# One product made twice: gate's high part written by VectorE, a second product on GpSimd for its low part

## The chip, the cores and the metric

The program runs on one core of one Trainium2 chip. Its time is in device microseconds, the median of several runs. TensorE, VectorE (DVE in the rows), ScalarE (ACT), GpSimd (POOL) and SyncE (SP, which only issues DMAs) each run their own list of instructions in order and wait for each other by semaphores.

## The reference

A small language-model tower: a token lookup with trained rows added, a Mamba-like mixer, and a feed-forward part with weights rounded to three values. The change lies in the mixer:

```python
h = h + mixer(layernorm(h))            # 4 sequences of 512 tokens, 512 wide
# mixer
z, xc, B, C, dt = split(rms(x) @ in_proj_w.T)         # 48 heads of 64, state 128
xc = silu(conv(xc))                                   # 4 taps
y_t = einsum(h_t, C_t) + D * x_t                      # h_t = exp(A dt) h + B x
y = rms(y, inner_norm_w) * silu(z)
out = y @ out_proj_w.T
```

## The kernel before

The mixer goes through 12 groups of 4 heads. A group has 16 slots (s = 0 to 15) of 128 tokens, four slots to a sequence. All engines run the same loop over groups and slots, written out by hand; each engine's part of slot s works on another age of the data, and semaphores count what is done. `wait(engine, sem, per_group, g, local)` waits until the semaphore stands at `per_group * g + local`. Matrix products that need float32 precision are made in three passes with operands split in a rounded part (`_hi`, fp32r) and the rest (`_lo`).

In slot s the engines do, in their order:

- TensorE: the projection (`p_proj`, 12 matmuls) for four slots ahead, the output product `p_o` of the slot before last (hi x hi, hi x lo, then g_lo x hi), the state products `p_y`, turns of x (`p_xt`, in slots with s % 4 of 2 or 3), and the state update `p_s` (not in s % 4 = 3). The projection of a slot can only begin when VectorE has emptied the bank; in slots with s % 4 = 3 it is L1306 of the slot before that frees it.
- ScalarE: `m_t` (L1075, L1079), `e_last`, `x_dec` (L1091), then `g_hi` (L1097), the squares `sq` (L1100), the emptying of a projection bank, in some slots a piece of the feed-forward weights (L1053) or a weight split (`wi_hi`, L1045).
- VectorE: `gate = y * z` of the slot before (L1284), the finish of x (`conv<-th_x,conv`, L1289, in s % 4 of 2 and 3), three taps (L1302) and a small fix of the first columns (L1306, `conv<-conv,head_in`) in s % 4 of 1 and 2, or `z` in the others, `m_t`, weight splits (`wi_lo`, L1167), the sum of the output `acc` (L1210), `y` (L1337), `c_dec` (L1346, which waits for the DMA of `e_row`), `h_next` (L1353).
- GpSimd: in even slots the squares are added to `y_acc` (L1392, two instructions behind one wait for `sq` of the same slot), then `g_lo = gate - g_hi` (L1401), then `h_dec` (L1421) for the next slot, which waits for VectorE's `h_next`, or in s % 4 = 3 for `c_dec`. In s % 4 = 2 there is no `h_dec`. In the last group it also takes the roots of the mean squares (begin in slot 11, finish in slot 12), adds the residual to `acc` (slots 13 and 14, two each) and takes roots for the feed-forward part (slots 15 and 16).
- SyncE: `cum_row` and `e_row` of the next slots (the latter released by `h_dec`), weights and, at the end, the loads of the feed-forward part.

`gate` and `y` are single buffers, `g_hi` and `g_lo` double ones. `y` may be written again when `sq_done` and `gate_done` say that it has been read.

## Time and profile before

| what | us |
|---|---|
| runs, median of 3 (lowest to highest) | 1560.46 (1558.27 to 1565.81) |
| the profiled execution: its time | 1561.61 |
| its span, first to last instruction | 1559.8 |
| mean granted TensorE clock | 0.965 of full |
| busy: TensorE, VectorE, ScalarE, GpSimd | 1445.0, 1279.3, 1193.3, 614.4 |

The span runs from a first part (lookup, norms, the common projections, to about 150 us) over the mixer's 12 groups (to about 1330 us, some 97 us for a group in the steady part) to the feed-forward part. In the rows an idle time in brackets is that of the engine just before the instruction, with what ended it; an engine can only lose time where such a wait, or a longer instruction, lies on the chain that ends last.

### The profile page before, as it was taken

The page shows a single profiled execution, that of the slowest core. Times are in us where ns is not written, and L with a number is a line of the kernel's source. Part 1 is how long each engine was busy: PE and PEld are TensorE (multiplying, and loading weights), DVE is VectorE, ACT ScalarE, POOL GpSimd, SP SyncE. Part 2 cuts the span into 40 slices and gives each one's busy share as a digit, 9 for nine tenths or more (in the row PEclk, how much of TensorE's full clock was granted, in tenths as well). Part 3 has the DMA queues.
Part 4 walks back from the last instruction along what each step waited for, and adds up shares of the span by engine and source line. Part 5 has one row for each costly group of instructions (what it writes and reads, how often), then busy time and mean ns, then how long its engine had stood idle before and what let it go on. Part 6 is the DMA issues. An engine that isn't in the chain of part 4 may idle for free.

```text
span 1559.8 us, 29208 instructions
## 1 busy us (share of the span) xinstructions
PE 1445.0 (93%) x8726; PEld 1049.8 (67%) x8726; DVE 1279.3 (82%) x2569; ACT 1193.3 (77%) x2923; POOL 614.4 (39%) x887
## 2 busy tenths in 40 slices
PE   6775799999999999999999999999999997679998
PEld 2553677777777777777777777777777775334454
DVE  7433698988988889889898898988989887799885
ACT  2444897787887887878878778788787886577887
POOL 6330123333333333333333333343333335677774
PEclk6886999999999999999999999999999999799999
DMA  4126754444343444443434434344343436400000
GB/s 142 41 88 231 213 167 125 113 125 126 115 131 112 133 120 122 120 125 121 123 119 126 123 116 129 113 129 123 118 126 115 135 110 222 158 8 21 21 28 35
DMA packets 101083, 182.00 MB, mean 117 GB/s; under 512 B 16080, under 2 KB 25296, under 8 KB 99216
## 3 DMA queue, kind: packets, MB, share of 16 engines
q1 hardware_dynamic: 99648, 175.94, 37.5%
q0 software_dynamic: 1280, 4.20, 0.9%
q8 instruction: 72, 1.18, 0.3%
q14 instruction: 83, 0.68, 0.1%
HBM read 164.50 MB, written 15.60 MB: 115 GB/s over the span
## 4 chain that ended last, share of the span: by engine, by line
PE 42%; DVE 24%; DMA 8%; issue 7%; ACT 7%; POOL 4%; DVEq 0%; SPq 0%; ACTq 0%; POOLq 0%
PE p_proj L933 16%; PE p_o L933 8%; DMA e_row<-ecum_scratch 7%; DVE conv L1302 7%; PE p_w L1584 5%; PE p_y L981 3%; PE p_y L983 3%; PE p_out L1599 2%; PE p_s L997 2%; ACT m_t L1075 2%; PE p_xt L991 2%; DVE y L1337 2%; DVE h_next L1353 2%; DVE conv L1289 2%; DVE acc L1210 1%
## 5 line engine op out<-in xcount | busy, mean ns | idle before, releaser
L933 PE MATMUL p_proj<-x_hi,wi_hi 128*128 128x512 f32 x768 | 237.8, 432 | 30.6 <-DVE conv L1306 16.6
L1075 ACT ACTIVATE m_t<-cum_row,cum_col 128x128 f32<-128x128 f32 x764 | 243.0, 391 | 16.8 <-DMA cum_row<-cum_scratch 9.4
L1401 POOL TENSOR_TENSOR g_lo<-gate,g_hi 128x256 fp32r<-128x256 f32 x192 | 148.2, 772 | 221.3 <-issue 97.3
L1302 DVE SCALAR_TENSOR_TENSOR conv<-p_proj,half,conv 128x511 f32<-128x511 f32 (+2 forms) x288 | 214.7, 745 | 8.4 <-ACT conv L1110 1.6
L933 PE MATMUL p_proj<-x_lo,wi_hi 128*128 128x512 f32 x768 | 209.6, 395 | 0.0
L933 PE MATMUL p_proj<-x_hi,wi_lo 128*128 128x512 f32 x768 | 208.2, 393 | 0.0
L1421 POOL TENSOR_TENSOR h_dec<-h_next,e_row 128x256 f32<-128x256 f32 x95 | 79.3, 835 | 274.4 <-DVE h_next L1353 274.4
L933 PEld LDWEIGHTS p_proj<-x_hi,wi_hi 128*128 128x128 f32 x768 | 138.7, 190 | 71.4 <-DVE conv L1306 22.6
L1346 DVE TENSOR_TENSOR c_dec<-e_row,c_t 128x512 f32<-128x512 f32 x190 | 130.4, 686 | 64.9 <-DMA e_row<-ecum_scratch 64.5
L1392 POOL TENSOR_TENSOR y_acc<-y_acc,sq 128x256 f32<-128x256 f32 x178 | 132.1, 742 | 106.0 <-ACT sq L1100 98.1
L933 PEld LDWEIGHTS p_proj<-x_lo,wi_hi 128*128 128x128 f32 x768 | 145.3, 189 | 33.9
L933 PEld LDWEIGHTS p_proj<-x_hi,wi_lo 128*128 128x128 f32 x768 | 144.9, 189 | 31.7
L1319 DVE TENSOR_TENSOR m_t<-m_t,cb 128x512 f32<-128x512 f32 x192 | 137.6, 716 | 23.5 <-ACT e_last L1083 22.1
L1091 ACT ACTIVATE x_dec<-x_tok,e_last 128x64 f32<-128x64 f32 x576 | 151.4, 334 | 0.0
L983 PE MATMUL p_y<-m_t,x_tok 128*64 128x128 f32 x1536 | 149.8, 274 | 0.0
L1584 PE MATMUL p_w<-tern,q_t 128*128 128x512 bf16 x512 | 125.5, 396 | 20.5 <-DVE ff_h L1843 16.8
L1131 ACT ACTIVATE th_x<-conv 128x512 f32<-128x512 f32 x96 | 60.4, 630 | 98.0 <-DVE conv L1306 97.7
L1210 DVE TENSOR_TENSOR acc<-acc,p_o 128x512 f32<-128x512 f32 x178 | 120.7, 678 | 9.5 <-PE p_o L933 9.1
L933 PE MATMUL p_o<-wo_hi,g_hi 128*128 128x512 f32 x384 | 122.6, 400 | 5.4 <-DVE acc L1210 5.1
L1079 ACT ACTIVATE m_t<-m_t 128x512 f32<-128x512 f32 x192 | 121.5, 633 | 6.1
L981 PE MATMUL p_y<-c_dec,h_next 128*64 128x128 f32 x1152 | 119.9, 287 | 4.6 <-DVE h_next L1353 4.6
L933 PE MATMUL p_o<-wo_hi,g_lo 128*128 128x512 f32 x384 | 121.5, 398 | 2.7 <-POOL g_lo L1401 2.7
(233 smaller groups left out, 2941.0 us busy)
## 6 DMA issues: line engine op xcount, KB each, us to landing
cum_row<-cum_scratch SPq DMA_DIRECT2D x191, 256.0 KB, 3.3
e_row<-ecum_scratch SPq DMA_DIRECT2D x190, 256.0 KB, 3.6
stage<-in_w_in SPq DMA_DIRECT2D x48, 256.0 KB, 3.8
acc<-in_w_ffn SPq DMA_DIRECT2D x12, 1024.0 KB, 7.8
stage<-in_w_ffn SPq DMA_DIRECT2D x48, 256.0 KB, 4.5
stage<-in_w_out SPq DMA_DIRECT2D x24, 256.0 KB, 3.4
tern_scratch<-piece SPq DMA_DIRECT2D x46, 128.0 KB, 1.8
tern<-tern_scratch SPq DMA_DIRECT2D x11, 512.0 KB, 12.3
```

The costliest lines, as they stand in the source:

```text
L933: last = pe.matmul(out, w[c], x[c], start=(p == 0 and c == 0 and not begun), stop=(p == len(passes) - 1 and c == len(w) - 1 and not more))
L981: pe.matmul(to, state[:, h, :], c_dec[:, h, :], start=True, stop=False)
L983: last = pe.matmul(to, x_tok[:, i % 2, q, h * HEAD:(h + 1) * HEAD], m_t[:, s % 2, h, :], start=False, stop=True)
L1075: ins = act.activation(m_t[:, (s + 1) % 2, h, :], cum_of(g, s + 1)[:, h, :], ACT.Relu, scale=-1.0, bias=cum_col[:, at, h:h + 1])
L1091: ins = act.activation(x_dec[:, h, :], x_tok[:, i % 2, q, h * HEAD:(h + 1) * HEAD], ACT.Identity, scale=e_last[:, s % 2, h:h + 1])
L1210: dve.tensor_tensor(k["acc"][:, t, :], k["acc"][:, t, :], p_o[:, :], ALU.add).then_inc(acc_done, 1)
L1302: dve.scalar_tensor_tensor(out=cv[:, back:], in0=p_proj[j % 2][:, 0:SEQ - back], scalar=half[:, 6 * j + tap:6 * j + tap + 1], in1=cv[:, ba ...
L1319: dve.tensor_tensor(m_now, m_now, k["cb"][:, (s + 1) % SLOTS, :].unsqueeze(1).to_broadcast([P, GH, P]), ALU.mult).then_inc(m_done, 1)
L1346: dve.tensor_tensor(c_dec[:, :, :], e_of(g, s + 1), k["c_t"][:, at].unsqueeze(1).to_broadcast([P, GH, P]), ALU.mult).then_inc(cdec_done, 1)
L1392: pool.tensor_tensor(k["y_acc"][:, at], k["y_acc"][:, at], parts[j], ALU.add).then_inc(sqa_done, 1)
L1401: pool.tensor_tensor(g_lo[:, (s - 1) % 2, :, :], gate[:, :, :], g_hi[:, (s - 1) % 2, :, :], ALU.subtract).then_inc(glo_done, 1)
L1584: last = pe.matmul(p[n % 2][:, :], q_t[:, t[1] % 2, w * KT + c, :], tern[:, w, at:at + DIM], start=(c == 0), stop=(c == KT - 1))
```

## The change

VectorE's product goes to `g_hi` instead of `gate`; it is rounded as it is written. ScalarE's copy from `gate` to `g_hi` is gone. GpSimd makes the same product once more, unrounded, into `gate`, and subtracts `g_hi` from it. Whoever waited for `gate_done` to know that `y` and `z2` were read now waits for `gate_done` (GpSimd) and `ghi_done` (VectorE).

```diff
@@ SyncE, last group, slot 12
                 wait(sp, gate_done, 16, LAST, 12)
+                wait(sp, ghi_done, 16, LAST, 12)
@@ ScalarE, slot s
                 if exists(g, s - 1):
-                    wait(act, gate_done, 16, g, s)
-                    wait(act, o_done, 16, g, s - 3)
-                    act.activation(g_hi[:, (s - 1) % 2, :, :], gate[:, :, :], ACT.Identity).then_inc(ghi_done, 1)
                     wait(act, y_done, 16, g, s)
@@ ScalarE, z2
                         wait(act, gate_done, 16, g, 4 * (i - 1))
+                        wait(act, ghi_done, 16, g, 4 * (i - 1))
@@ VectorE, head of slot s
                     wait(dve, y_done, 16, g, s)
-                    wait(dve, glo_done, 16, g, s - 1)
+                    wait(dve, o_done, 16, g, s - 3)
                     i, q = (s - 1) // CHUNKS, (s - 1) % CHUNKS
                     wait(dve, z_done, 8, g, x_count(i, GT - 1))
-                    dve.tensor_tensor(gate[:, :, :], y[:, :, :],
-                                      z2[:, i % 2, :, q * P:(q + 1) * P], ALU.mult).then_inc(gate_done, 1)
+                    dve.tensor_tensor(g_hi[:, (s - 1) % 2, :, :], y[:, :, :],
+                                      z2[:, i % 2, :, q * P:(q + 1) * P], ALU.mult).then_inc(ghi_done, 1)
@@ VectorE, ahead of y
                     wait(dve, gate_done, 16, g, s)
+                    wait(dve, ghi_done, 16, g, s)
@@ GpSimd, slot s, behind the sums of squares
                 if exists(g, s - 1):
+                    i, q = (s - 1) // CHUNKS, (s - 1) % CHUNKS
+                    wait(pool, y_done, 16, g, s)
+                    wait(pool, z_done, 8, g, x_count(i, GT - 1))
+                    wait(pool, glo_done, 16, g, s - 1)
+                    pool.tensor_tensor(gate[:, :, :], y[:, :, :],
+                                       z2[:, i % 2, :, q * P:(q + 1) * P], ALU.mult).then_inc(gate_done, 1)
+                    wait(pool, gate_done, 16, g, s)
                     wait(pool, ghi_done, 16, g, s)
```

On GpSimd, in the steady part of the mixer, before: from slot 1 of a sequence to the first slot of the next (names: `sq` squares, `e_row` a decay row).

```order
L1401 TENSOR_TENSOR g_lo<-gate,g_hi 128x256
L1421 TENSOR_TENSOR h_dec<-h_next,e_row 128x256
L1392 TENSOR_TENSOR y_acc<-y_acc,sq 128x256 x2
L1401 TENSOR_TENSOR g_lo<-gate,g_hi 128x256 x2
L1421 TENSOR_TENSOR h_dec<-h_first,e_row 128x256
L1392 TENSOR_TENSOR y_acc<-y_acc,sq 128x256 x2
L1401 TENSOR_TENSOR g_lo<-gate,g_hi 128x256
```

The same stretch of the changed kernel.

```order
L1403 TENSOR_TENSOR gate<-y,z 128x256
L1408 TENSOR_TENSOR g_lo<-gate,g_hi 128x256
L1428 TENSOR_TENSOR h_dec<-h_next,e_row 128x256
L1392 TENSOR_TENSOR y_acc<-y_acc,sq 128x256 x2
L1403 TENSOR_TENSOR gate<-y,z 128x256
L1408 TENSOR_TENSOR g_lo<-gate,g_hi 128x256
L1403 TENSOR_TENSOR gate<-y,z 128x256
L1408 TENSOR_TENSOR g_lo<-gate,g_hi 128x256
L1428 TENSOR_TENSOR h_dec<-h_first,e_row 128x256
L1392 TENSOR_TENSOR y_acc<-y_acc,sq 128x256 x2
L1403 TENSOR_TENSOR gate<-y,z 128x256
L1408 TENSOR_TENSOR g_lo<-gate,g_hi 128x256
```

Each g_lo has a product ahead of it, and in even slots the product stands behind the pair on `y_acc`. On ScalarE, a slot with s % 4 = 0, before:

```order
L1083 ACTIVATE e_last<-m_t 128x4
L1091 ACTIVATE x_dec<-x_tok,e_last 128x64 x4
L1097 ACTIVATE g_hi<-gate 128x256
L1100 ACTIVATE sq<-y 128x2x128
L1110 ACTIVATE conv<-p_proj,half 128x512
```

And in the changed kernel:

```order
L1084 ACTIVATE e_last<-m_t 128x4
L1092 ACTIVATE x_dec<-x_tok,e_last 128x64 x4
L1098 ACTIVATE sq<-y 128x2x128
L1108 ACTIVATE conv<-p_proj,half 128x512
```

One instruction is gone, the rest stands as it did. VectorE's list keeps its order and length: `gate<-y,z` reads `g_hi<-y,z` in the same places.

## Rows read from the trace of the kernel before

**Rows 1.** The page: span, busy time by engine, the chain that ended last.

```profile
span 1559.8 us, 29208 instructions
PE 1445.0 (93%) x8726; PEld 1049.8 (67%) x8726; DVE 1279.3 (82%) x2569; ACT 1193.3 (77%) x2923; POOL 614.4 (39%) x887
PE 42%; DVE 24%; DMA 8%; issue 7%; ACT 7%; POOL 4%; DVEq 0%; SPq 0%; ACTq 0%; POOLq 0%
```

**Rows 2.** Busy time by stretch, steady mixer: busy us (instructions), clock, DMA share, GB/s.

```profile
600.00:800.00 200.00, 197.56 (x1240) 152.57 (x1240) 172.67 (x355) 163.50 (x454) 68.66 (x92) 1.00 0.43 123
```

**Rows 3.** Groups of instructions: busy us, mean ns | idle us before, who ended it.

```profile
L1401 POOL TENSOR_TENSOR g_lo<-gate,g_hi 128x256 fp32r<-128x256 f32 x192 | 148.2, 772 | 221.3 <-issue 97.3 <-DMA e_row<-ecum_scratch 62.1 <-DVE h_next L1353 39.0
...
L1284 DVE TENSOR_TENSOR gate<-y,z 128x256 f32<-128x256 f32 x192 | 82.2, 428 | 0.8 <-issue 0.7
...
L1097 ACT ACTIVATE g_hi<-gate 128x256 fp32r<-128x256 f32 x192 | 78.2, 407 | 34.6 <-DVE gate L1284 34.1
```

**Rows 4.** TensorE's timeline, projections of slots 10, 11, then 6, 7 of the next group.

```profile
611.30 1.24 PE L933 MATMUL p_proj<-x_hi,wi_hi 128*128 128x512 f32 x4
...
618.34 1.19 PE L933 MATMUL p_proj<-x_hi,wi_hi 128*128 128x512 f32 x4 [0.53 <-DVE conv L1306]
...
781.27 1.28 PE L933 MATMUL p_proj<-x_hi,wi_hi 128*128 128x512 f32 x4
...
787.49 0.82 PE L933 MATMUL p_proj<-x_hi,wi_hi 128*128 128x512 f32 x2
```

**Rows 5.** Timeline of slot 10, VectorE and GpSimd: start us, us.

```profile
614.64 0.67 POOL L1421 TENSOR_TENSOR h_dec<-h_next,e_row 128x256 f32<-128x256 f32 x1 [4.55 <-DVE h_next L1353]
614.75 1.11 DVE L1289 SCALAR_TENSOR_TENSOR conv<-th_x,conv 128x512 f32<-128x512 f32 x1
...
615.67 1.60 POOL L1392 TENSOR_TENSOR y_acc<-y_acc,sq 128x256 f32<-128x256 f32 x2 [0.35 <-ACT sq L1100]
...
617.23 0.73 POOL L1401 TENSOR_TENSOR g_lo<-gate,g_hi 128x256 fp32r<-128x256 f32 x1
618.12 0.16 DVE L1306 TENSOR_TENSOR conv<-conv,head_in 128x3 f32<-128x3 f32 x1
```

**Rows 6.** Timeline of slot 2.

```profile
666.00 0.73 POOL L1401 TENSOR_TENSOR g_lo<-gate,g_hi 128x256 fp32r<-128x256 f32 x1
666.26 0.49 DVE L1306 TENSOR_TENSOR conv<-conv,head_in 128x3 f32<-128x3 f32 x1
```

**Rows 7.** Timeline of slot 0 and the head of slot 1.

```profile
651.25 1.05 ACT L1091 ACTIVATE x_dec<-x_tok,e_last 128x64 f32<-128x64 f32 x4
...
652.51 0.40 ACT L1100 ACTIVATE sq<-y 128x256 f32<-128x256 f32 x1
...
652.99 1.54 POOL L1392 TENSOR_TENSOR y_acc<-y_acc,sq 128x256 f32<-128x256 f32 x2 [1.84 <-ACT sq L1100]
653.86 0.60 DVE L1337 SCALAR_TENSOR_TENSOR y<-conv,d_chan,p_y 128x128 f32<-128x128 f32 x2 [0.35 <-PE p_y L983]
...
655.30 0.69 DVE L1346 TENSOR_TENSOR c_dec<-e_row,c_t 128x512 f32<-128x512 f32 x1 [0.84 <-DMA e_row<-ecum_scratch]
```

**Rows 8.** Timeline of slot 8, VectorE's weight split.

```profile
605.49 0.95 DVE L1167 TENSOR_TENSOR wi_lo<-stage,wi_hi 128x512 fp32r<-128x512 f32 x1 [2.00 <-ACT wi_hi L1045]
```

**Rows 9.** Timeline of slot 4 and the head of slot 5.

```profile
677.22 1.61 POOL L1392 TENSOR_TENSOR y_acc<-y_acc,sq 128x256 f32<-128x256 f32 x2 [1.46 <-ACT sq L1100]
...
679.72 0.69 DVE L1346 TENSOR_TENSOR c_dec<-e_row,c_t 128x512 f32<-128x512 f32 x1 [0.36 <-DMA e_row<-ecum_scratch]
```

**Rows 10.** Timeline, head of slot 13.

```profile
631.96 0.69 DVE L1346 TENSOR_TENSOR c_dec<-e_row,c_t 128x512 f32<-128x512 f32 x1 [1.41 <-DMA e_row<-ecum_scratch]
```

**Rows 11.** Timeline of ScalarE, first group, slot 5.

```profile
194.68 0.42 ACT L1097 ACTIVATE g_hi<-gate 128x256 fp32r<-128x256 f32 x1 [1.82 <-DVE gate L1284]
```

**Rows 12.** Timeline of slot 12 of the last group.

```profile
1306.99 1.54 POOL L1392 TENSOR_TENSOR y_acc<-y_acc,sq 128x256 f32<-128x256 f32 x2 [0.84 <-POOL ff_r L96]
1307.06 0.60 DVE L1337 SCALAR_TENSOR_TENSOR y<-conv,d_chan,p_y 128x128 f32<-128x128 f32 x2 [0.37 <-ACT sq L1100]
```

## The prediction

> **What bounds the kernel now.** I read the page first: a span of 1559.8 us, TensorE busy for 93% of it, VectorE 82%, ScalarE 77%, GpSimd 39% [rows 1]. The profiled execution took 1561.6 us of its own, 1.1 us over the median 1560.46 of the runs; my sum is made against 1561.6 and 1.1 is taken off at the end. Then the busy time by stretch: in the mixer's steady part TensorE is busy 197.56 of 200 us at full granted clock (1.00, the 2.4 GHz level), VectorE 173, ScalarE 164 and GpSimd 69 [rows 2]. So TensorE is the bound of most slots, and little can be won. But the chain that ended last names VectorE for 24% and DMA for 8%, beside TensorE's 42% [rows 1]: it changes sides within every group of heads. Where, TensorE's own timeline shows. From the projection of slot 10 to that of slot 11 it takes 618.34 - 611.30 = 7.04 us; the same work one group later, in slot 6, takes 787.49 - 781.27 = 6.22 us [rows 4]. The 0.8 us between is a wait for VectorE's last small tap instruction (`conv<-conv,head_in`, L1306), which ended at 618.28 [rows 5]; the projection began 0.06 us behind it. The other two slots with s % 4 = 2 have the same wait, smaller (slot 6 hardly). So VectorE's late time at L1306 in slots 2, 10 and 14 goes straight onto the end, and slot 6 has about 0.05 us to spare.
>
> **Part 1: ScalarE's copy is gone.** It removes 192 instructions of 407 ns, 78 us of ScalarE's busy time, and the 34.6 us that ScalarE idled for VectorE's product in front of them [rows 3]. In a slot `sq` moves up by about 0.3 us: in slot 0 the copy stood between the end of `x_dec` (651.25 + 1.05) and `sq` at 652.51 [rows 7]. TensorE gains nothing from it directly. What ScalarE's earliness would feed is: the weight split (VectorE idled 2.00 us for `wi_hi` in slot 8 [rows 8]), the piece in slot 4, and the first group, where ScalarE also sums the feed-forward weights and a copy waited 1.82 us for VectorE [rows 11]. I count -2 us for the first group, an estimate: about five of its slots by 0.4 us.
>
> **Part 2: VectorE's product writes g_hi.** Same inputs, same 128x256, another output type. The trace has no such product with rounding; below, it could not cost under its present 428 ns, above the bound is GpSimd's 772 ns for one that rounds [rows 3]. I take 428 ns, since a VectorE instruction is the nearer row: 0. Its dropped wait (for g_lo of the slot before) and its new one (output of s - 3) were both long over.
>
> **Part 3: GpSimd's own product.** 192 new instructions, read 2 x 256 values; nearest are g_lo (772 ns mean, 0.73 undisturbed) and half of the `y_acc` pair (1.54 / 2) [rows 3, 5, 7]. I take 0.75 us; the ends are 0.67 (`h_dec` [rows 5]) and 1.2. 144 us on an engine that idles 60% is no cost by itself. It costs at three kinds of places.
>
> (a) *Behind the square sums.* In even slots GpSimd adds `sq` to `y_acc` twice first, and that pair waits for ScalarE. The next `y` on VectorE overwrites what the product reads, so it now waits for GpSimd. Slot 0: pair from 652.99 - 0.30 = 652.69 to 654.23, product to 654.95, `y` from 655.0 instead of 653.86, ended at 655.6; `c_dec` stood at 655.30, held by its DMA, and moves to 655.5 [rows 7]. g_lo then runs to 655.74, and `c_dec` also reads two SBUF inputs (see b): another 0.15. Slot 0 costs 0.35. Slot 4: the pair started at 677.22, now 676.92, product to 679.2, `y` to 679.85, g_lo to 680.0, against a `c_dec` at 679.72: 0.25 [rows 9]. Slot 12: `y` moves by about 1.1 us as in slot 0, but `c_dec` behind it waits 1.41 us for its DMA [rows 10]: 0, covered by that wait; without the cover it would be 1.1. Slot 8: ScalarE's 0.3 us gain and the longer wait cancel: 0. Slots 2, 6, 10, 14: `y` comes later than the product anyway.
>
> (b) *VectorE and GpSimd exclude each other* when both read two SBUF inputs. In slot 10 `h_dec` started 0.11 us ahead of `conv<-th_x,conv`, which then took 1.11 us, where `c_dec` of the same size takes 0.69 [rows 5, 7]. In slot 2, g_lo started at 666.00, and L1306 at 666.26 took 0.49 us and ended with it; in slot 10, with GpSimd idle since 617.96, it took 0.16 [rows 5, 6]. The taps (one input in PSUM) pass untouched. Now shift GpSimd by the product: in slot 10 the pair still ends near 617.25 (it is held back by `conv<-th_x,conv`, so an earlier `sq` does not help), the product runs 617.23 to 617.97, g_lo 618.03 to 618.77. L1306 wants to start at 618.12. If GpSimd is first, L1306 ends about 618.77 instead of 618.28: 0.48 us, and TensorE's wait grows by all of it. Slot 14 has the same spacing (lead 0.09 us), slot 6 a lead of about 0.12. The trace shows GpSimd winning from a lead of 0.11; at 0.09 the end is open, 0 or 0.48 each. I take 0.48 for slot 6, half of it for slots 10 and 14: 0.96 in all.
>
> (c) *Slots 3, 7, 11, 15.* No `h_dec` comes first, so the product is released with `y`, waits behind `c_dec` and holds the product of VectorE up by about 0.2; g_lo then meets `m_t` less than before. Net 0.1 each, 0.3 where it reaches TensorE.
>
> A rule of the Trainium skill bears on (b). SBUF — State Buffer, section Who interferes with whom, has it that VectorE and GpSimd share one read interface under an exclusive lock: who issues first keeps it for the whole instruction, the other fully blocks, and issue order decides. Rows 5 and 6 agree (1.11 against 0.69, 0.49 against 0.16). Taken to the letter GpSimd would win at any lead; that is the first rival below, and (b) would be 1.44 instead of 0.96.
>
> **Part 4: the end of the mixer.** In the last group GpSimd also takes roots and adds residuals, ahead of the product in its order. Slot 12: the pair started at 1306.99, `y` at 1307.06 [rows 12]; product after the pair puts `y` 1.9 us later, 1.1 of it past the DMA wait that follows. Slots 13 and 14 add some 0.5 and 1.3 by the residual adds, slot 16 0.8 before the roots that the feed-forward part waits for. Together about 4 us; bounds 1 (only slot 16) and 6. SP's new wait and the later `gate_done` let the last rows of `ecum` go 3 us later; they have more than that until `c_dec` of slot 14.
>
> **Sum.** A group: 0.35 + 0.25 + 0.96 + 0.3 - 0.05 (slack of slot 6) = 1.8 us. Ten full groups 18, the last one up to slot 11 1.6, end +4, first group -2: +21.6. 1561.6 + 21.6 - 1.1 = **1582 us**, 1.4% slower.
>
> **Rivals.**
> - *GpSimd wins at every lead*, however short: slots 10 and 14 cost 0.48 each, some 5 us more: 1587. For it speaks the win at 0.11; against it only that nothing shorter is in the rows. Chance 0.22.
> - *VectorE wins the race* at slots 6, 10 and 14: (b) falls away, 10.3 us less: 1572. For it speaks a lead under 0.1 us, against it `h_dec`'s win at 0.11. Chance 0.18.
> - *Hidden*: slack that I don't see takes (a) to (c), and the end costs 1: within 0.5%, about 1562. Against it is TensorE's wait for L1306, which has no slack. 0.13.
> - *Faster*: the product ends before `y` is due in slots 0, 4 and 8, and ScalarE's 0.3 us comes through in two of them: 2 x 0.3 x 11 + 2 = 9 us, 1552. It decides if the product ends before 653.86 in slot 0, that is if the pair started 1.1 us earlier; `x_dec` alone ends at 652.30 [rows 7], so that speaks against it. 0.09.
> - *Worse*: the exclusion hits VectorE in four more slots of each group, 0.43 each: 4 x 0.43 x 11 = 19 us more, 1601. For it, every moved GpSimd instruction moves the next one. 0.08.
> - My forecast, the mixed case, 0.30; its own range 1575 to 1592.
>
> Half a per cent (7.8 us) is about what a measurement here tells from no change: faster 0.09, same 0.15, slower 0.76. The range 1563 to 1597 leaves out the faster case, a third of the hidden one and half of the worse one: 0.17. The sum for slower, 0.78, gives 0.02 to no change, since 1572 lies near the border.
>
> **What would show it.** After: `y` (slots 0, 4, 8, 12) idle for GpSimd's product by name, some 0.3 to 1.1 us each; L1306 at 0.5 to 0.65 us in slot 6 and in some of slots 10 and 14, against 0.16; the projections of slots 7, 11 and 15 idle for it, up to 1 us, where slot 11 now shows 0.53 [rows 4]; ScalarE about 78 us less busy, GpSimd about 144 more; VectorE's product with the same mean when undisturbed. If L1306 stays short and `y` doesn't wait, I am wrong and the time lies near 1562. If `c_dec` waits longer for its DMA, something I took as fixed has moved.

## The result, and the profile after

The changed kernel took 1581.41 us (median of 4 runs, 1578.15 to 1582.97) against 1560.14 us of the kernel before (4 runs): 1.0121 times as long, with a 95% interval of 1.0102 to 1.014. The prediction was 1582, 1.4% slower, with 1563 to 1597 as its range. The sum came out. Several of its terms did not, and one of its mechanisms turned out to be half of what happens; the experiments show which.

Three names are used from here on. The *fix* is VectorE's small instruction `conv<-conv,head_in` behind the taps. The *pair* is GpSimd's two additions to `y_acc`. An instruction is *shut out* when it has started in the record but is held until an instruction of the other engine has ended.

The page of the kernel after: span, busy time, and the chain that ended last. It answers to [rows 1].

```profile
span 1580.8 us, 29242 instructions
PE 1448.4 (92%) x8704; PEld 1053.3 (67%) x8726; DVE 1288.7 (82%) x2569; ACT 1131.0 (72%) x2731; POOL 803.5 (51%) x1079
PE 35%; DVE 26%; issue 10%; ACT 8%; DMA 6%; POOL 5%; DVEq 1%; SPq 0%; POOLq 0%; ACTq 0%
```

ScalarE lost 62 us of busy time, not 78: its 192 copies are gone (78.2 us, [rows 3]), but the rest of its work grew by some 16. GpSimd gained 189, not 144, since its own instructions were also held up more. The groups of instructions of the whole span, as in [rows 3], show where:

```profile
L1337 DVE SCALAR_TENSOR_TENSOR y<-conv,d_chan,p_y 128x128 f32<-128x128 f32 x384 | 115.4, 341 | 58.0 <-POOL gate L1403 57.0
L1403 POOL TENSOR_TENSOR gate<-y,z 128x256 f32<-128x256 f32 x192 | 163.9, 854 | 61.6 <-DVE y L1337 56.0
L1408 POOL TENSOR_TENSOR g_lo<-gate,g_hi 128x256 fp32r<-128x256 f32 x192 | 167.9, 874 | 50.8 <-POOL gate L1403 19.3
```

`y` idles 57.0 us for GpSimd's product, `g_lo` takes 874 ns instead of 772, and the new product 854 ns where 0.75 us had been assumed. What this does to TensorE is in the same view of 250 to 970 us alone: its projections before, then its projections and transposes after. Before, the transposes (`p_xt`) idled 0.0 us.

```profile
L933 PE MATMUL p_proj<-x_hi,wi_hi 128*128 128x512 f32 x480 | 147.5, 429 | 9.3 <-DVE conv L1306 8.9
```

```profile
L934 PE MATMUL p_proj<-x_hi,wi_hi 128*128 128x512 f32 x472 | 145.0, 429 | 16.0 <-DVE conv L1305 15.8
L992 PE MATMUL p_xt<-ident_f,conv 128*128 128x128 f32 x236 | 38.7, 287 | 3.1 <-DVE conv L1288 3.1
```

TensorE's waits grow from 9.3 to 19.1 us in 720, or by 1.3 us in each group of heads; its instructions take what they took. A group grows by 1.43 us, from 96.86 to 98.29 (from the mark of slot 11, VectorE's `half<-params`, in the first group to that in the last: 968.6 and 982.9 us for ten groups). After that the last group up to its last projection costs 1.0 us more, the stretch from there to the first matmul of the feed-forward part 4.4 more (42.1 to 46.5, both counted at the weight loads), and the feed-forward part 1.1; up to the first mark 0.2. Together this is 21.0 us, the difference in span. Only the ten groups and the 4.4 us stand clear of scatter: where a profiled kernel of the experiments runs the same instructions as the kernel before (e2, e5, e6, e7, e8 below, on other chips), the first mark lies between 232.0 and 237.1 us (233.55 before), the feed-forward part takes 220.9 to 222.7 (221.2 before), and in e2, e5, e6 and e7 the stretch ahead of it takes 42.4 to 43.4.

Slot 10 in the timeline after (start us, us; VectorE, GpSimd, then TensorE's projection of slot 11). It answers to [rows 4, 5].

```profile
619.80 1.95 POOL L1392 TENSOR_TENSOR y_acc<-y_acc,sq 128x256 f32<-128x256 f32 x2
621.71 0.72 POOL L1403 TENSOR_TENSOR gate<-y,z 128x256 f32<-128x256 f32 x1
622.51 0.72 POOL L1408 TENSOR_TENSOR g_lo<-gate,g_hi 128x256 fp32r<-128x256 f32 x1
622.61 0.64 DVE L1305 TENSOR_TENSOR conv<-conv,head_in 128x3 f32<-128x3 f32 x1
623.30 1.19 PE L934 MATMUL p_proj<-x_hi,wi_hi 128*128 128x512 f32 x4 [1.04 <-DVE conv L1305]
```

The fix of three columns takes 0.64 us instead of 0.16: `g_lo` began 0.10 us ahead of it and ended at 623.23, the fix at 623.25. TensorE waits 1.04 us where it waited 0.53. And slot 0 with the head of slot 1, as in [rows 7]:

```profile
658.26 1.54 POOL L1392 TENSOR_TENSOR y_acc<-y_acc,sq 128x256 f32<-128x256 f32 x2 [1.19 <-ACT sq L1098]
659.75 0.73 POOL L1403 TENSOR_TENSOR gate<-y,z 128x256 f32<-128x256 f32 x1
660.57 0.74 POOL L1408 TENSOR_TENSOR g_lo<-gate,g_hi 128x256 fp32r<-128x256 f32 x1
661.07 0.61 DVE L1337 SCALAR_TENSOR_TENSOR y<-conv,d_chan,p_y 128x128 f32<-128x128 f32 x2 [1.98 <-POOL gate L1403]
661.59 0.68 DVE L1346 TENSOR_TENSOR c_dec<-e_row,c_t 128x512 f32<-128x512 f32 x1
```

`y` waits for the product behind the late pair, and `c_dec` then follows at once: its rows had been there already.

### The profile page after: what moved, and what is told of

It reads as the page before. It is cut to its first block, busy times and chain, and to the rows that moved or that the text cites. A ratio compares the mean times of both kernels' runs of the same rounds, so it can differ in the third digit from the quotient of the medians.

```text
span 1580.8 us, 29242 instructions
## 1 busy us (share of the span) xinstructions
PE 1448.4 (92%) x8704; PEld 1053.3 (67%) x8726; DVE 1288.7 (82%) x2569; ACT 1131.0 (72%) x2731; POOL 803.5 (51%) x1079
## 4 chain that ended last, share of the span: by engine, by line
PE 35%; DVE 26%; issue 10%; ACT 8%; DMA 6%; POOL 5%; DVEq 1%; SPq 0%; POOLq 0%; ACTq 0%
PE p_proj L934 13%; DVE conv L1301 8%; PE p_o L934 7%; DMA e_row<-ecum_scratch 5%; PE p_w L1591 5%; PE p_y L982 3%; ACT m_t L1076 3%; DVE h_next L1353 2%; PE p_y L984 2%; PE p_out L1606 2%; DVE conv L1288 2%; PE p_xt L992 2%; DVE y L1337 2%; POOL gate L1403 2%; POOL y_acc L1392 2%
## 5 line engine op out<-in xcount | busy, mean ns | idle before, releaser
L1403 POOL TENSOR_TENSOR gate<-y,z 128x256 f32<-128x256 f32 x192 | 163.9, 854 | 61.6 <-DVE y L1337 56.0
L1408 POOL TENSOR_TENSOR g_lo<-gate,g_hi 128x256 fp32r<-128x256 f32 x192 | 167.9, 874 | 50.8 <-POOL gate L1403 19.3
L1392 POOL TENSOR_TENSOR y_acc<-y_acc,sq 128x256 f32<-128x256 f32 x178 | 137.2, 771 | 79.4 <-ACT sq L1098 71.1
L1337 DVE SCALAR_TENSOR_TENSOR y<-conv,d_chan,p_y 128x128 f32<-128x128 f32 x384 | 115.4, 341 | 58.0 <-POOL gate L1403 57.0
L1318 DVE TENSOR_TENSOR m_t<-m_t,cb 128x512 f32<-128x512 f32 x192 | 132.9, 692 | 21.6 <-ACT e_last L1084 21.1
L1591 PE MATMUL p_w<-tern,q_t 128*128 128x512 bf16 x496 | 122.1, 395 | 23.4 <-DVE ff_h L1850 15.9
L1428 POOL TENSOR_TENSOR h_dec<-h_first,e_row 128x256 f32<-128x256 f32 x48 | 31.8, 662 | 216.3 <-DVE c_dec L1346 216.3
```

Of the source, the lines that this page charges most:

```text
L1318: dve.tensor_tensor(m_now, m_now, k["cb"][:, (s + 1) % SLOTS, :].unsqueeze(1).to_broadcast([P, GH, P]), ALU.mult).then_inc(m_done, 1)
L1337: ins = dve.scalar_tensor_tensor(out=y[:, j, :], in0=conv[:, i % 2, j, q * P:(q + 1) * P], scalar=k["d_chan"][:, bass.ds(g * GT + j, 1)], ...
L1392: pool.tensor_tensor(k["y_acc"][:, at], k["y_acc"][:, at], parts[j], ALU.add).then_inc(sqa_done, 1)
L1403: pool.tensor_tensor(gate[:, :, :], y[:, :, :], z2[:, i % 2, :, q * P:(q + 1) * P], ALU.mult).then_inc(gate_done, 1)
L1408: pool.tensor_tensor(g_lo[:, (s - 1) % 2, :, :], gate[:, :, :], g_hi[:, (s - 1) % 2, :, :], ALU.subtract).then_inc(glo_done, 1)
L1591: last = pe.matmul(p[n % 2][:, :], q_t[:, t[1] % 2, w * KT + c, :], tern[:, w, at:at + DIM], start=(c == 0), stop=(c == KT - 1))
```

## The experiments

Worked out from VectorE's timeline for the reader of the experiments: the mean time from the end of `y` in one slot to its end in the next, over the ten full groups of each profiled execution, in us. An even slot and the odd one behind it are taken together where one's loss is the other's gain. e1 to e12 are the experiments, in the order in which they ran.

| slots | before | after | predicted change | e6 | e5 | e9 | e10 | e12 |
|---|---|---|---|---|---|---|---|---|
| 0+1 | 12.60 | 12.94 | +0.35 | 13.05 | 13.36 | 12.53 | 12.39 | 12.36 |
| 4+5 | 12.14 | 12.62 | +0.25 | 12.83 | 12.92 | 12.01 | 12.04 | 11.80 |
| 8+9 | 13.49 | 13.28 | 0 | 13.41 | 13.32 | 13.12 | 13.11 | 13.08 |
| 12+13 | 11.23 | 11.18 | 0 | 11.27 | 11.49 | 11.09 | 11.10 | 10.93 |
| 2 | 6.34 | 6.33 | 0 | 6.33 | 6.08 | 6.33 | 6.09 | 6.09 |
| 6 | 6.76 | 6.69 | +0.43 | 6.66 | 6.45 | 6.95 | 6.57 | 6.71 |
| 10 | 7.03 | 7.49 | +0.24 | 7.40 | 7.36 | 7.43 | 7.17 | 7.18 |
| 14 | 6.46 | 6.74 | +0.24 | 6.89 | 6.44 | 6.48 | 6.23 | 6.17 |
| 3, 7, 11, 15 | 20.81 | 21.01 | +0.3 | 20.65 | 21.02 | 20.97 | 22.05 | 22.23 |
| group | 96.86 | 98.28 | +1.8 | 98.49 | 98.44 | 96.92 | 96.75 | 96.55 |

**e1: the change without GpSimd's product.** The kernel after; `g_lo` is `g_hi` minus itself, so the low part is zero.

```
-                    pool.tensor_tensor(gate[:, :, :], y[:, :, :],
-                                       z2[:, i % 2, :, q * P:(q + 1) * P], ALU.mult).then_inc(gate_done, 1)
-                    wait(pool, gate_done, 16, g, s)
                     wait(pool, ghi_done, 16, g, s)
...
-                    pool.tensor_tensor(g_lo[:, (s - 1) % 2, :, :], gate[:, :, :], g_hi[:, (s - 1) % 2, :, :],
+                    pool.tensor_tensor(g_lo[:, (s - 1) % 2, :, :], g_hi[:, (s - 1) % 2, :, :], g_hi[:, (s - 1) % 2, :, :],
```

With no product to wait for, the waits for `gate_done` go too.

> The changed kernel without GpSimd's product: g_lo becomes g_hi minus g_hi, so the low part of gate is left out of the output product (it is zero). ScalarE has no copy and VectorE still writes g_hi rounded. My account (all of the 21 us come from GpSimd's added product): no slower than the kernel before, 1552 to 1558 us, with VectorE's product at 0.42 us as before. Rival (the rounded write on VectorE or the moved waits cost): near 1581 us, or at least above 1565, with VectorE's product longer than 0.43 us.

Measured: 1558.78 us, ratio to before 0.9958 [0.9942, 0.9973]. Two lines of it, 250 to 970 us (VectorE's product, TensorE's projections):

```profile
L1281 DVE TENSOR_TENSOR g_hi<-y,z 128x256 fp32r<-128x256 f32 x120 | 50.1, 418 | 0.0
L933 PE MATMUL p_proj<-x_hi,wi_hi 128*128 128x512 f32 x479 | 147.9, 430 | 4.3 <-DVE conv L1303 3.9
```

Writing rounded costs VectorE nothing: 418 ns, against 416 in the same stretch before. So GpSimd's product and what hangs on it cost the whole slow-down and this gain too: 1.0121 - 0.9958 = 1.6%, about 25 us. The gain of 0.4% is not ScalarE's relief alone. In e1 `g_lo` no longer waits for ScalarE's copy, and it takes 0.61 us undisturbed instead of 0.73, as it reads one tile twice; the fix of slots 2, 6, 10 and 14 is then held less, by 0.24 us a group in all, and `conv<-th_x,conv` of slots 10 and 14 by 0.47. What belongs to ScalarE can be read from VectorE's waits: for `wi_hi` in slot 8 it falls by 0.31 us a group, for ScalarE's piece in slot 4 by 0.29, and both fall by the same in the kernel after. In slots 0 and 1 of e1 `c_dec` waits 0.87 us longer for its rows, so part of what is won elsewhere is lost there.

**e2: an unused product on GpSimd, in the kernel before.** It stands ahead of `g_lo` in groups 1 to 10. Nothing waits for it, least of all `y`.

```
                 if exists(g, s - 1):
+                    if 0 < g < LAST:
+                        wait(pool, y_done, 16, g, s)
+                        wait(pool, spare_done, 16, g - 1, s)
+                        pool.tensor_tensor(k["ones"][:, :].bitcast(BF16).rearrange("p (a m) -> p a m", a=2), k["b_tok"][:, 0:2, :],
+                                           k["cb"][:, 0:2, :], ALU.mult).then_inc(spare_done, 1)
                     wait(pool, ghi_done, 16, g, s)
```

> The kernel before, with a product of two constant tiles on GpSimd ahead of g_lo in each slot of groups 1 to 10 (160 of 192); its result is used by nobody, and no y waits for it. It keeps the exclusion of VectorE and GpSimd and leaves out the wait of y and the end of the mixer. My account: 0.75 us a group from the last tap fix in slots 10 and 14, some 0.1 to 0.3 from slots 3, 7, 11 and 15: 8 to 10 us slower than before, 1569 to 1571, with the tap fix at 0.4 to 0.65 us in slots 10 and 14. Rival (the cost is y waiting for the product, and the exclusion costs nothing): within 3 us of the kernel before.

Measured: 1585.28 us, 1.0118 [1.0091, 1.0145]; a group takes 98.60 us. That is the whole cost of the change in its groups, with ScalarE's copy still there and no wait of `y`. My 8 to 10 us were half of the measured 18.5. What they left out is `c_dec`: in slots 1, 5, 9 and 13 it takes 0.32, 0.38, 0.14 and 0.07 us longer than before, 0.91 a group. Either `y`'s wait costs nothing in the kernel after, or this takes its place where it is gone.

**e3: the kernel after, with `y` of slots 0, 4, 8 and 12 in a buffer of its own** (`th_x`, free in those slots), so that it need not wait for the product.

```
+        def y_of(s):
+            return y if s % 4 else th_x[:, 0:GT * P].rearrange("p (j m) -> p j m", j=GT)
...
-                    wait(dve, gate_done, 16, g, s)
-                    wait(dve, ghi_done, 16, g, s)
+                    if s % 4:
+                        for read in (sq_done, gate_done, ghi_done):
+                            wait(dve, read, 16, g, s - 1 if s % 4 == 1 else s)
```

ScalarE's write of `th_x` in the slot behind waits for the readers of that `y` instead; ScalarE's `th_x` never idled for them in its profile.

> The changed kernel, with y of slots 0, 4, 8 and 12 written into the free tile th_x, so that y of these slots need not wait for the reading of the y before (the th_x of the next slot waits for its readers instead). My account: the wait of y for the product, 0.35 us in slot 0 and 0.25 in slot 4 of 11 groups, and in the last group slot 12, falls away: 6 to 9 us faster than the changed kernel, 1572 to 1576. Rival (the exclusion is all): 1579 to 1583. Y's idle time for GpSimd's product (57 us) should fall to that of slots 13 to 15 of the last group.

Measured: 1582.44 us, 1.0108 [1.0082, 1.0134], not to be told from the 1.0121 of the kernel after; a group takes 98.02 us against 98.29. The wait is gone in these slots, and slot 4 with the head of slot 5 shows what came in its place (here `y` is written to `th_x`):

```profile
682.54 1.60 POOL L1399 TENSOR_TENSOR y_acc<-y_acc,sq 128x256 f32<-128x256 f32 x2 [1.61 <-ACT sq L1101]
684.07 0.59 DVE L1344 SCALAR_TENSOR_TENSOR th_x<-conv,d_chan,p_y 128x128 f32<-128x128 f32 x2
684.10 0.73 POOL L1410 TENSOR_TENSOR gate<-y,z 128x256 f32<-128x256 f32 x1
684.91 0.74 POOL L1415 TENSOR_TENSOR g_lo<-gate,g_hi 128x256 fp32r<-128x256 f32 x1
685.08 1.12 DVE L1353 TENSOR_TENSOR c_dec<-e_row,c_t 128x512 f32<-128x512 f32 x1 [0.41 <-DMA e_row<-ecum_scratch]
```

`c_dec` is due at 685.08, when its rows have landed, and finds `g_lo` at work since 684.91. It ends 1.12 us later instead of 0.69. In the kernel before `g_lo` ran ahead of `c_dec`. In slot 0:

```profile
654.49 0.74 POOL L1401 TENSOR_TENSOR g_lo<-gate,g_hi 128x256 fp32r<-128x256 f32 x1
```

It ended at 655.23, and `c_dec` started at 655.30 [rows 7], 0.07 us clear of it. Over ten groups `c_dec` of e3 is 0.14 us longer than before in slot 1, 0.29 in slot 5 and 0.26 in slot 9. So the product costs nearly the same either way: with the wait, `y` is late; without it, `c_dec` is shut out. Not all of it is that: in slots 0 and 1, which take 0.38 us more than before, `c_dec` also waits 0.33 us longer for its rows, and why was not looked into.

**e4: the tap fix ahead of the taps**, in the kernel after, to take it out of `g_lo`'s reach.

```
+                        dve.tensor_tensor(cv[:, 0:TAPS - 1], cv[:, 0:TAPS - 1], head_in[:, j, :], ALU.add
+                                          ).then_inc(conv_done, 1)
                         for tap in (2, 1, 0):
...
-                        dve.tensor_tensor(cv[:, 0:TAPS - 1], cv[:, 0:TAPS - 1], head_in[:, j, :], ALU.add
-                                          ).then_inc(conv_done, 1)
```

> The changed kernel, with the fix of the first three columns (two SBUF inputs) ahead of the three taps (one input in PSUM) instead of behind them, so that TensorE's bank is free with the last tap. My account: in slots 10 and 14 GpSimd's g_lo no longer holds back the release of the bank, but it holds back m_t, the next instruction with two SBUF inputs, by the same 0.5 us, and VectorE's lateness passes on to the next such slot: 2 to 8 us faster than the changed kernel, 1573 to 1579. Rival (the tap fix alone is what TensorE loses): 8 us or more faster, below 1573. Rival (exclusion is not the cause): no change, 1580 to 1583.

Measured: 1601.3 us, 1.0221 [1.0196, 1.0246]: 1% slower than the kernel after, where I expected it faster. Slot 13 of its timeline, and the fix in the groups of 250 to 970 us:

```profile
648.32 0.67 POOL L1427 TENSOR_TENSOR h_dec<-h_next,e_row 128x256 f32<-128x256 f32 x1 [1.10 <-DVE h_next L1352]
648.42 0.58 DVE L1298 TENSOR_TENSOR conv<-conv,head_in 128x3 f32<-128x3 f32 x1
...
L1298 DVE TENSOR_TENSOR conv<-conv,head_in 128x3 f32<-128x3 f32 x58 | 32.2, 555 | 0.0
```

The fix no longer meets `g_lo`; it meets `h_dec`, which VectorE's own `h_next` releases 0.10 us ahead of it, in seven of its eight slots (in slot 6 it is undisturbed in eight groups of ten): 555 ns on average, against 326 in the kernel after. The time follows the exclusion, also where it makes things worse; the place was badly chosen.

**e5: three writes in place of the unused product.** As e2, with an operation that reads nothing.

```
+                        for n in range(3):
+                            if n:
+                                wait(pool, spare_done, 48, g - 1, 3 * s + n)
+                            pool.memset(k["ones"][:, :].bitcast(BF16), 0.0).then_inc(spare_done, 1)
```

> The kernel before, with three GpSimd memsets of 256 values (they read nothing) where the unused product of two constants stood; groups 1 to 10, about as long. It moves g_lo by the same time. Theory A (what costs is VectorE shut out by GpSimd's reads): only the moved g_lo can shut VectorE out, in the tap fix of slots 10 and 14; the c_dec, the product of VectorE and wi_lo are met no more. 6 to 10 us above the kernel before, against the 18 us of the unused product. Rival (GpSimd's being later is what costs, whatever it reads): 16 to 20 us. Second rival (all of the cost is the reads of the product itself): 0 to 3 us.

Measured: 1580.8 us, 1.0119 [1.01, 1.0138], in the range of the rival that I had given it: the new instruction need not read anything to cost as much. That reading makes no difference does not follow, as the two kernels lose their time in different places. The three writes take 1.05 us where the product takes 0.74, so they put `g_lo` off by more. In this kernel the fix is never shut out, `c_dec` is (250 to 970 us; then slot 0 with the head of slot 1, and the head of slot 5):

```profile
L1307 DVE TENSOR_TENSOR conv<-conv,head_in 128x3 f32<-128x3 f32 x59 | 9.5, 162 | 2.0
L1347 DVE TENSOR_TENSOR c_dec<-e_row,c_t 128x512 f32<-128x512 f32 x117 | 84.1, 719 | 34.4 <-DMA e_row<-ecum_scratch 34.2
...
663.32 1.05 POOL L1406 MEMSET ones<- 128x256 bf16 x3
664.34 0.74 POOL L1409 TENSOR_TENSOR g_lo<-gate,g_hi 128x256 fp32r<-128x256 f32 x1
664.55 1.08 DVE L1347 TENSOR_TENSOR c_dec<-e_row,c_t 128x512 f32<-128x512 f32 x1 [1.24 <-DMA e_row<-ecum_scratch]
...
689.72 1.24 POOL L1409 TENSOR_TENSOR g_lo<-gate,g_hi 128x256 fp32r<-128x256 f32 x1
690.93 0.62 POOL L1429 TENSOR_TENSOR h_dec<-h_next,e_row 128x256 f32<-128x256 f32 x1
691.06 0.77 DVE L1285 TENSOR_TENSOR gate<-y,z 128x256 f32<-128x256 f32 x1 [0.36 <-issue]
```

It is `g_lo`, an instruction of the kernel before, that does the harm, because it comes later. Its largest part is one that the kernel after cannot have. In slot 5 `g_lo` ended at 690.96; VectorE's product, which by the code of the kernel before (and so of e2 and e5 to e8) waits for the `g_lo` ahead of it, came 0.36 us late and then met `h_dec`. The product's waits and longer times in slots 1, 5 and 13 make 1.27 us a group, `c_dec` 0.40 and the weight split of slot 10 another 0.44, while the fix gives 0.50 back. The change drops that wait, so e5 shows the kind of harm and not its size in the kernel after. In e2 the same product loses 0.14 us a group in slots 1 and 5, in e6 0.43 in slot 5. The table shows the two places moving against one another: with e5 slots 0+1, 4+5 and 12+13 lose 1.8 us together, while slots 2, 6 and 14 gain 0.6.

**e6 and e7: the unused product in even slots only, and in odd slots only.**

```
+                    if 0 < g < LAST and s % 2 == 0:
...
+                        wait(pool, spare_done, 8, g - 1, s // 2)
```

> The kernel before, with GpSimd's unused product of two constants in even slots only, groups 1 to 10. Theory A: the prediction had nearly all of its cost in even slots (the tap fix of 2, 6, 10 and 14 is met there by the moved g_lo): 11 to 14 of the 18 us. Rival (each product costs wherever VectorE is late, and half of VectorE's instructions that it meets stand in odd slots): 7 to 10 us.

> The same in odd slots only. Theory A: 3 to 6 us (the prediction put 0.3 us a group there). Rival: 8 to 11 us, with TensorE's transposes of slot 11 waiting for the VectorE product ahead of them, as in the kernel after, and slots 2 and 10 late because VectorE is late from slots 1 and 9. If the two kernels' costs don't add up to 18 us, the costs hide one another.

Measured: even slots 1580.14 us, 1.012 [1.0099, 1.014]; odd slots 1564.91 us, 1.0015 [1.0004, 1.0027]. About 19 and 2 us by these ratios, against 18.5 for both: all of the cost but 2 us is in even slots, more than I expected. Those are the slots in which GpSimd adds the pair of squares first. In an odd slot GpSimd idled 3.4 us or more in the kernel before, ahead of `g_lo` or of `h_dec`, and the same instruction is nearly free. The head of slot 1 in e6, where the two start together:

```profile
660.55 1.30 DVE L1347 TENSOR_TENSOR c_dec<-e_row,c_t 128x512 f32<-128x512 f32 x1 [0.72 <-DMA e_row<-ecum_scratch]
660.55 0.74 POOL L1407 TENSOR_TENSOR g_lo<-gate,g_hi 128x256 fp32r<-128x256 f32 x1
```

**e8: an unused product in the last group only**, ahead of `g_lo`, in the kernel before.

```
+                    if g == LAST:
+                        wait(pool, gate_done, 16, g, s)
+                        wait(pool, spare_done, 16, g - LAST, s)
+                        pool.tensor_tensor(k["ones"][:, :].bitcast(BF16).rearrange("p (a m) -> p a m", a=2), gate[:, :, :],
+                                           gate[:, :, :], ALU.mult).then_inc(spare_done, 1)
```

> The kernel before, with an unused product by GpSimd (gate times gate, into an unused place) ahead of g_lo in the last group only. Theory A: the 4.8 us that the kernel after lost between its last projection and the first matmul of the feed-forward part are GpSimd's own lateness, since it stands behind roots and residual adds there: 3 to 5 us above the kernel before, all of it in that stretch. Rival: it is y's wait for the product (2.2 to 3.2 us in each of three slots there), which this kernel hasn't got: 0 to 1.5 us.

Measured: 1563.09 us, 1.0003 [0.9991, 1.0015]; from the last projection to the feed-forward part 42.6 us, against 42.1 before and 46.5 after. The kernels that are unchanged in this group take 42.1 to 43.4, so GpSimd's own lateness shows no cost there. What remains for the 4.4 us is `y`'s wait, in the kernel after (slots 12 and 14 of the last group, with 2.20 us in slot 13 between them; in [rows 12] `y` waited for ScalarE, 0.37), then slot 14 of e3:

```profile
1324.68 0.60 DVE L1337 SCALAR_TENSOR_TENSOR y<-conv,d_chan,p_y 128x128 f32<-128x128 f32 x2 [2.40 <-POOL gate L1403]
...
1337.76 0.60 DVE L1337 SCALAR_TENSOR_TENSOR y<-conv,d_chan,p_y 128x128 f32<-128x128 f32 x2 [3.18 <-POOL gate L1403]
...
1334.93 0.60 DVE L1344 SCALAR_TENSOR_TENSOR y<-conv,d_chan,p_y 128x128 f32<-128x128 f32 x2 [3.81 <-POOL gate L1410]
```

In e3 `y` waited in neither slot 12 nor slot 13; in slot 14 it waited 3.81 us instead of 3.18, and the stretch took 46.2 us. So the waits of slots 12 and 13 were worth 0.3 us, and slot 14 meets GpSimd's lateness in any case. No kernel freed slot 14 alone; that the rest is its wait is what remains, it was not shown.

**e9: the pair of additions last.** The kernel after, with `sum_squares` behind `g_lo`.

```
-                if not (g == LAST and s >= 14):
-                    sum_squares(g, s)
                 if exists(g, s - 1):
...
                                        ALU.subtract).then_inc(glo_done, 1)
+                if not (g == LAST and s >= 14):
+                    sum_squares(g, s)
```

> The kernel after, with GpSimd's two additions of sq to y_acc behind its product and g_lo, instead of ahead of them. Theory A, mended by the runs before: what costs is the work that stands behind that late pair. In slots 0, 4 and 12 the product behind it either holds up y (as in the kernel after) or lets g_lo shut out the next c_dec (as where y had a buffer of its own); with the pair last, y must not idle for the product and c_dec must stay at 0.69 us: 0.9 to 1.0 us a group less, and most of the 4.8 us at the mixer's end. In slots 10 and 14 the pair now meets the tap fix in g_lo's place, so that cost stays. 10 to 14 us below the kernel after: ratio to before 1.003 to 1.006. Rival (GpSimd's longer busy time costs in whatever order): no change, 1.012.

Measured: 1565.64 us, 1.0039 [1.0026, 1.0052], as expected. A group takes 96.92 us, against 96.86 before, though GpSimd does as much as in the kernel after. Its lines of `y` and `c_dec` (250 to 970 us), then slot 0 with the head of slot 1:

```profile
L1337 DVE SCALAR_TENSOR_TENSOR y<-conv,d_chan,p_y 128x128 f32<-128x128 f32 x240 | 71.9, 340 | 4.1 <-PE p_y L984 3.3
L1346 DVE TENSOR_TENSOR c_dec<-e_row,c_t 128x512 f32<-128x512 f32 x120 | 82.5, 688 | 29.3 <-DMA e_row<-ecum_scratch 29.2
...
651.92 1.06 POOL L1406 TENSOR_TENSOR g_lo<-gate,g_hi 128x256 fp32r<-128x256 f32 x1
652.94 1.53 POOL L1392 TENSOR_TENSOR y_acc<-y_acc,sq 128x256 f32<-128x256 f32 x2
653.89 0.61 DVE L1337 SCALAR_TENSOR_TENSOR y<-conv,d_chan,p_y 128x128 f32<-128x128 f32 x2 [0.35 <-PE p_y L984]
655.32 0.69 DVE L1346 TENSOR_TENSOR c_dec<-e_row,c_t 128x512 f32<-128x512 f32 x1 [0.82 <-DMA e_row<-ecum_scratch]
```

The product and `g_lo` fill the time in which GpSimd used to wait for `sq`; the pair, for which nobody waits soon, ends at 654.47. `y` waits for TensorE alone and `c_dec` is shut out no more. Slot 10 keeps its loss (7.43 us), as expected, since the pair now meets the fix (0.45 us). In slot 14 the fix is shut out too (0.50), but `conv<-th_x,conv` is held 0.25 us less than before, and the slot takes 6.48. Slot 6 has a new loss (6.95, fix 0.68). In the last group `y` still waits 0.49, 1.36 and 2.69 us in slots 12 to 14, and the mixer's end takes 44.9 us, 2.8 more than before where the kernel after took 4.4 more.

**e10 and e11: the pair behind the tap fix too**, in slots 2, 6, 10 and 14; e10 on the kernel after, e11 on the kernel before.

```
+                if not (g == LAST and s >= 14):
+                    if s % 4 == 2:
+                        wait(pool, conv_done, 8 * TAP_OPS, g, TAP_OPS * x_count((s + 3) // 4, 1))
+                    sum_squares(g, s)
```

> The same, and in slots 2, 6, 10 and 14 the pair also waits until VectorE's tap fix is done. Theory A: the tap fix takes 0.16 us in all four slots (0.59, 0.59, 0.41 and 0.32 in the kernel after), TensorE's waits for it shrink by as much, and with ScalarE's relief kept the time is 6 to 14 us below the kernel before: ratio 0.991 to 0.996. Rival (the pair then meets m_t and c_dec instead, and VectorE loses there what it wins at the fix): 1.000 to 1.006.

> The kernel before, with the same order: g_lo first, then the pair, in slots 2, 6, 10 and 14 behind the tap fix. Theory A: the fix falls from 0.43 and 0.47 us in slots 2 and 6 to 0.16, 0.5 us a group and up to 0.1 in the others: 4 to 7 us less, ratio 0.995 to 0.998. If g_lo, which here waits for ScalarE's copy, holds the pair back into c_dec, it is 1.000 or more.

Measured: e10 1563.69 us, 1.0032 [1.0019, 1.0044]; e11 1559.12 us, 1.0005 [0.9993, 1.0016]. The first step of theory A came true in both, its gain in neither. Fix and `c_dec` in e10 (250 to 970 us):

```profile
L1305 DVE TENSOR_TENSOR conv<-conv,head_in 128x3 f32<-128x3 f32 x59 | 9.5, 162 | 2.0
L1346 DVE TENSOR_TENSOR c_dec<-e_row,c_t 128x512 f32<-128x512 f32 x120 | 87.8, 732 | 31.1 <-DMA e_row<-ecum_scratch 31.1
```

The fix takes 162 ns everywhere, and `c_dec` goes from 688 ns in e9 to 732, which over the 120 of them in this stretch gives back 5 us of the 10 saved at the fix. Slots 2, 6, 10 and 14 gain 1.1 us a group over e9 and the odd slots behind them lose as much (22.05 against 20.97): some 0.24 us at `c_dec` in each of slots 3, 7 and 15, and 0.28 at its wait for the rows in slot 3. That is the rival's account. In e11 the fix takes 0.16 us in the four slots too; they gain 0.63 us a group over the kernel before and slots 3, 7, 11 and 15 lose 0.58.

**e12: GpSimd copies, the pair last.** VectorE writes its product in fp32 as before; GpSimd rounds it to `g_hi` in place of ScalarE, and subtracts.

```
-                    act.activation(g_hi[:, (s - 1) % 2, :, :], gate[:, :, :], ACT.Identity).then_inc(ghi_done, 1)
...
+                    wait(pool, gate_done, 16, g, s)
+                    wait(pool, o_done, 16, g, s - 3)
+                    pool.tensor_copy(g_hi[:, (s - 1) % 2, :, :], gate[:, :, :]).then_inc(ghi_done, 1)
+                    wait(pool, ghi_done, 16, g, s)
```

> A version meant to beat both: VectorE writes its product in fp32 as in the kernel before, GpSimd (not ScalarE) copies it rounded to g_hi and subtracts for g_lo, and the pair of additions stands last. Theory A: as in the kernel after with the pair last, the pair's place keeps the longer GpSimd work off y and c_dec; GpSimd now starts behind VectorE's product instead of beside it, so that product keeps its 0.42 us (0.63 in slots 11 and 15 of the kernel after), and ScalarE's relief stays: ratio 0.996 to 1.001. Rival (a GpSimd copy of this size takes 0.75 us or more and meets VectorE as the product did): 1.003 to 1.006, as with the product.

Measured: 1560.08 us, 0.9993 [0.9982, 1.0003]. This is inside the expected range, and no better than the kernel before as far as this can tell. The copy in its profile, with one input instead of two (0.39 us undisturbed):

```profile
L1396 POOL CAST g_hi<-gate 128x256 fp32r<-128x256 f32 x192 | 103.4, 538 | 155.7 <-issue 141.2 <-DMA e_row<-ecum_scratch 8.6 <-DVE gate L1281 5.0
```

It is 1.3% faster than the change as made, by two choices: what stands first, worth 0.8% in e9 alone, and which operation GpSimd gets (538 ns instead of 854) with its later start, which make up the 0.5% between e9 and e12 and were not tried apart. None of the complete versions beat the kernel before by more than the measurement tells.

## Why the prediction was right, and which of its steps weren't

**What bounds the kernel** was read rightly: TensorE's instructions took as long as before, and its waits for the fix made most of the loss (6.7 of 9.8 us in 720), with one wait that the prediction did not have, that of its transposes for VectorE's `conv<-th_x,conv` (3.1 us in 720).

**Part 1, ScalarE.** The copy costs nothing to drop. The two places that the prediction named, the weight split and the piece, did feed on it: VectorE's waits there fell by 0.31 us in slot 8 and 0.29 in slot 4 of each group, which the sum had at nothing. Most of this is taken back by later waits: slots 8+9 are 0.21 us shorter, but so are they in e2, where the copy still stands, and in e1 a group is only 0.30 us shorter than before in all. The -2 us for the first group can't be found. From the first `y` to `half` of slot 11 the changed kernel took 72.5 us against 75.1 before, but the kernels that are unchanged in this group (e2, e5 to e8) took 73.0 to 76.5, and their first `y` came at 158.4 to 160.6 us. The first mark moved by +0.2.

**Part 2, VectorE rounding.** Right: 0 (418 ns against 416 in e1).

**Part 3 (a), behind the square sums.** Sizes: slots 0 and 1 +0.34 (predicted 0.35), slots 4 and 5 +0.48 (0.25), slots 12 and 13 -0.05 (0, covered by the DMA wait as said): 0.82 for 0.60 in the first two. In slot 0 `y` comes 1.33 us later and 0.88 us of that vanish in `c_dec`'s wait for its rows, as the prediction had it. But the mechanism had only half of it. `y`'s wait is one form of the lateness; e3 took it away and `c_dec` was shut out by `g_lo` in its place. The prediction had this as an extra 0.15 us in slot 0, not as a second cost that stands behind the first and is nearly as large.

**Part 3 (b), the exclusion.** The rule was right and one of its places wrong. Slots 10 and 14: the fix is shut out in every group (mean 0.57 and 0.59 us, against 0.19 in each before), +0.46 and +0.28 for the 0.24 each that I took as half of 0.48. The open case, a lead of 0.08 to 0.10 us, goes to GpSimd: 0.10 in slot 10 above. That is what the first rival had. In three groups of slot 10 and two of slot 14 it is the product that the fix meets, not `g_lo` (0.42 us). Slot 10 has another cost that the prediction left out, `wi_lo` behind the fix, 0.16 us longer.

Slot 6: +0.48 predicted (0.43 with the slack), -0.07 measured. This is the step that failed, in two ways. I had one group for slot 6, and a quiet one (the fix took 0.20 us in it; it lies two groups behind that of slot 10, not one). In most others of the kernel before the fix already lost the same race there (mean 0.39 us over ten):

```profile
592.85 0.73 POOL L1401 TENSOR_TENSOR g_lo<-gate,g_hi 128x256 fp32r<-128x256 f32 x1
593.05 0.55 DVE L1306 TENSOR_TENSOR conv<-conv,head_in 128x3 f32<-128x3 f32 x1
```

And after, the lead of 0.12 us that the prediction gave GpSimd went to VectorE in seven groups of ten (mean of all 0.31): the fix starts up to 0.13 us ahead of `g_lo` and takes 0.16, and in six of them `g_lo` is the one that is held. First one of these, then one of the three in which GpSimd leads:

```profile
696.52 0.16 DVE L1305 TENSOR_TENSOR conv<-conv,head_in 128x3 f32<-128x3 f32 x1
696.64 1.24 POOL L1408 TENSOR_TENSOR g_lo<-gate,g_hi 128x256 fp32r<-128x256 f32 x1
...
794.76 0.72 POOL L1408 TENSOR_TENSOR g_lo<-gate,g_hi 128x256 fp32r<-128x256 f32 x1
794.85 0.66 DVE L1305 TENSOR_TENSOR conv<-conv,head_in 128x3 f32<-128x3 f32 x1
```

**Part 3 (c), odd slots.** +0.20 for 0.3, nearly all of it in slot 11 (+0.14), where the product is released with `y` and meets `half` (0.38 us instead of 0.16). e7 bounds the odd slots' share from another side: 2 us in ten groups.

**Part 4, the end.** 4.4 us for 4. The sum is near and its terms are not. GpSimd's lateness ahead of the roots had 0.8 us, and e8 shows none beyond scatter. Slot 12 had 1.1, slot 13 0.5; e3 freed both, and the end took 0.3 us less. Slot 14 had 1.3, and what is left, about 4, would be its; no run frees it alone.

**The sum** was 1.8 us a group and is 1.43: (a) 0.2 too small, slots 10 and 14 0.26 too small, slot 6 0.5 too large, slots 8+9 0.2 too large, the odd slots 0.1 too large. Ten groups came to 14.3 us for 18, the last one to 1.0 for 1.6. The first group's 2.2, the end's 0.4 and the feed-forward part's 1.1 (predicted 0) go the other way, and 1582 met 1581.4 because these misses cancel in part. That it met so closely is luck.

The Trainium skill, SBUF — State Buffer, section Who interferes with whom, has the one that issues first keep the shared read interface while the other fully blocks. The races shown agree where one instruction was clearly ahead: 0.64 us at a lead of 0.10, 0.58 at 0.10, 1.12 at 0.17. At leads under 0.03 us the order of the starts in the record does not tell the winner, and between 0.03 and 0.10 four of GpSimd's 63 leads went to VectorE (see the last section); whether the order of issue was another there, no trace shows.

## What to carry to other kernels

When an engine off the critical path gets one more instruction, its price is not in what that instruction does but in which old instruction behind it now comes late, and whom that one blocks: look at what each engine runs first while others wait on it, and put the work that nobody waits for last. A wait may hide an exclusion, and then little is gained when it is removed; price the next obstacle behind a wait before paying to take it away. An unused instruction put into the kernel before is a stand-in for the change only as far as the waits around it are the same. And a place read off one group is a sample: list the same instruction over all groups before calling it quiet.

## What the runs showed of the hardware that was not expected

- A GpSimd instruction that reads nothing can cost as much as one that reads two inputs, by making the two-input one behind it late (three writes of 1.05 us in e5: 18.5 us; a product of 0.74 in e2: 18.5). The places differ, and part of e5's cost is a wait that the change doesn't have.
- A very small lead decides. Over all 14 traces, where `c_dec`, `m_t`, `wi_lo` or `conv<-th_x` met GpSimd's product, `g_lo`, `h_dec` or pair and GpSimd started 0.03 to 0.10 us ahead, VectorE was held in 59 meetings of 63; where VectorE started as much ahead, GpSimd was held in all 115. Closer than 0.03 either can win. In e6 both start at 660.55 and `c_dec` takes 1.30 us. In e10 both start at 505.06 and `g_lo` does:

```profile
505.06 0.69 DVE L1318 TENSOR_TENSOR m_t<-m_t,cb 128x512 f32<-128x512 f32 x1 [0.65 <-ACT e_last L1084]
505.06 1.29 POOL L1406 TENSOR_TENSOR g_lo<-gate,g_hi 128x256 fp32r<-128x256 f32 x1
```

- What a held instruction takes once it is free is less than its whole time: `c_dec` of 0.69 us ended 0.55 us behind `g_lo` in e3 (686.20 against 685.65), the fix of 0.16 us ended 0.02 behind it in the kernel after (623.25 against 623.23).
- The exclusion holds GpSimd up too: its product took 854 ns on average in the kernel after and 0.73 us undisturbed, and `g_lo` at 696.64 took 1.24 us, as `m_t` had started 0.04 us ahead of it.
